# Gates, logits and mixes of four attention heads in one chain per block of rows

**Profiler page.** How to read it: one execution, slowest core, us unless ns; L and a number is a source line. 1 busy time by engine, 2 the same in 40 slices (tenths; PEclk the granted TensorE clock), 3 DMA queues, 4 the chain that set the end, 5 groups by cost and what they waited for, 6 DMA issues and landing times.

```text
span 2948.0 us, 36755 instructions
## 1 busy us (share of the span) xinstructions
PE 2272.2 (77%) x11735; PEld 1203.6 (41%) x11735; DVE 1923.8 (65%) x3186; ACT 1729.2 (59%) x4070; POOL 1594.0 (54%) x1630
## 2 busy tenths in 40 slices
PE   0025858898888988788787888898888888888886
PEld 0012424444444544344343444444444454445442
DVE  6988668766876587675766668785764455544451
ACT  0004437665676566565665757676576666766683
POOL 6674477774667457464555536767366645650000
PEclk9999658978797678887788888887798787989796
DMA  4446455564556545454345554556545544453110
GB/s 98 94 103 130 93 124 118 114 138 120 105 112 135 117 90 120 105 127 105 80 112 106 123 122 93 112 115 129 105 95 114 128 97 97 96 104 91 39 32 15
DMA packets 203217, 305.97 MB, mean 104 GB/s; under 512 B 44593, under 2 KB 103410, under 8 KB 203026
## 3 DMA queue, kind: packets, MB, share of 16 engines
q0 software_dynamic: 51200, 104.96, 24.3%
q1 hardware_dynamic: 151826, 198.68, 23.4%
HBM read 239.47 MB, written 62.95 MB: 103 GB/s over the span
## 4 chain that ended last, share of the span: by engine, by line
PE 51%; DVE 22%; ACT 13%; issue 9%; DMA 4%; SPq 1%; ACTq 0%; DVEq 0%
PE PVO L809 10%; PE G L793 8%; PE MX L766 8%; DVE mx L992 7%; ACT MX L613 6%; PE PVO L708 4%; DVE top L938 4%; DVE score L940 3%; DMA q_st<-mrow 3%; PE G L751 3%; ACT probs L603 3%; PE G L832 2%; PE G L838 2%; PE G L819 2%; PE MX L773 2%
## 5 line engine op out<-in xcount | busy, mean ns | idle before, releaser
L500 POOL DMA_INDIRECT fetched<-table,index x1600 | 1583.0, 989 | 1037.4 <-DVE agg L958 489.6
L992 DVE TENSOR_REDUCE mx<-MX 128x1 fp32r<-128x640 f32 (+6 forms) x704 | 719.9, 1026 | 574.0 <-PE MX L773 567.8
L603 ACT ACTIVATE probs<-G 128x512 f32<-128x512 f32 (+1 forms) x1216 | 682.5, 577 | 575.9 <-PE G L796 328.8
L613 ACT ACTIVATE MX<-MX,mx 128x128 f32<-128x128 f32 (+7 forms) x1024 | 732.0, 718 | 173.7 <-DVE mx L992 169.4
L793 PE MATMUL G<-q_st,k_st 97*128 97x512 f32 (+3 forms) x1536 | 649.7, 469 | 105.4 <-DMA q_st<-mrow 43.1
L766 PE MATMUL MX<-k_st,q_st 96*128 96x512 f32 (+3 forms) x1536 | 556.6, 450 | 159.8 <-ACT MX L613 121.9
L708 PE MATMUL PVO<-still 128*128 128x256 bf16 x1391 | 408.8, 294 | 0.0
L766 PEld LDWEIGHTS MX<-k_st,q_st 96*128 96x128 f32 x1536 | 302.1, 232 | 251.3 <-ACT MX L613 164.7
L809 PE MATMUL PVO<-probs,v_sb 128*32 128x512 f32 (+3 forms) x3072 | 402.7, 603 | 0.1
L793 PEld LDWEIGHTS G<-q_st,k_st 97*128 97x128 f32 x1536 | 313.7, 223 | 212.2 <-DMA q_st<-mrow 56.8
L938 DVE MAX8 top<-score 128x8 f32<-128x1024 f32 x256 | 312.6, 1221 | 2.5
(11 more groups left out here) (145 smaller groups left out, 2055.0 us busy)
## 6 DMA issues: line engine op xcount, KB each, us to landing
q_st<-q_cols SPq DMA_DIRECT2D x192, 256.0 KB
adj_t<-in_adj SPq DMA_DIRECT2D x64, 512.0 KB, 4.2
q_cols<-q_hl SPq DMA_DIRECT2D x64, 512.0 KB, 3.6
fetched<-table,index POOLq DMA_INDIRECT x1600
rep<-sx_cols SPq DMA_DIRECT2D x256, 64.0 KB
k_st<-sx_cols SPq DMA_DIRECT2D x192, 64.0 KB
sx_cols<-sx_hl SPq DMA_DIRECT2D x16, 512.0 KB, 4.6
xa<-in_x SPq DMA_DIRECT2D x8, 512.0 KB, 10.7
```

Source lines behind the costliest of these rows:

```text
L500: pool.indirect_dma_start(fetched[k % 2][:, r, :], None, table[k // T][:, :], bass.IndirectOffsetOnAxis(ap=index[:, k % IDX, r:r + 1], axi ...
L603: act.activation(probs[k % NP][:, 0:ne * w], gbank("score", k)[:, 0:ne * w], ACT.Exp)\
L613: last = act.activation(MX[k % 2][:, base:base + n_cols], MX[k % 2][:, base:base + n_cols], ACT.Exp, bias=mx[j % 2][:, e, t:t + 1].bitcast ...
L992: dve.tensor_reduce(mx[j % 2][:, e0:e0 + ne, t], src, AX.X, ALU.max, negate=True).then_inc(mx_dve, 1)
```

**Starting point.**

| | before |
|---|---|
| median of 3 runs | 2963.05 us (2953.15 to 2970.89) |
| profiled execution | 2949.78 us, span 2948.0 us |
| TensorE (PE) busy | 2272.2 us, 77% |
| VectorE (DVE) busy | 1923.8 us, 65% |
| ScalarE (ACT) busy | 1729.2 us, 59% |
| GpSimd (POOL) busy | 1594.0 us, 54% |
| chain that ended last | PE 51%, DVE 22%, ACT 13%, issue 9%, DMA 4% |

**Task.**

```python
qkv = jnp.einsum('bnest,bntd->bnesd', att, v)
qkv = jnp.where(pad[:, :, None], 0.0, qkv)
out = jnp.transpose(qkv, (0, 1, 3, 2, 4)).reshape(b, nh, s, ne * d)
gs = softmax(jnp.einsum('bnsf,nef->bnse', out, gate_w) + gate_b[None, :, None, :], axis=-1)
mixed = jnp.einsum('bnsed,bnse->bnsd', out.reshape(b, nh, s, ne, d), gs)
resid = sx[jnp.arange(nh), jnp.arange(nh)]
hn = layernorm(mixed + resid, ln_g, ln_b)      # over the 32 channels of a head
```

**Change tried.** The chain from logits to mixes is run once per block for its four heads, with `o_t` in six buffers. The logits come out turned (`lgt`) and are transposed back (`lg_r`). The gates are written twice, at columns 0 to 15 and 32 to 47 of `gr`; after the transpose the second copy becomes the remainder of rounding to fp32r (`gr_lo`), and one fp32r product per head spreads both. `stack` is cut from `centre`, so the mixes come out centred; the residual is centred once per half (`res`, `res_c`) and added on VectorE (`t_yc`). The bias of the graph layer is one product of the block's width. The planned lead of maxima before scores grows from 5 to 6.5 us. Some buffers are merged (`xn` into `xa`, `mixed` to one, `w_in` into `v_sb`).

```diff
-            start[j] = max(end.get(j - 1, 0), begin + need + 5)
+            start[j] = max(end.get(j - 1, 0), begin + need + 6.5)
...
-            for d, name in ((3, "out_o"), (6, "lg"), (6.6, "gate1"), (9.2, "gate_ex"),
-                            (10.5, "gate2"), (12.5, "gr_t"), (13, "gr_c"), (14.7, "gt"), (16.2, "og"),
-                            (18.2, "mix"), (18.7, "mix_c")):
-                at(t + d, name, j)
-        at(end[NH * f + NH - 1] + 21, "mix_store", f)
...
+            at(t + 3, "out_o", j)
+        t = end[NH * f + NH - 1]
+        for d, name in ((6, "lgt"), (6.6, "lgt_c"), (8.4, "lg_r"), (9.2, "gate1"), (12, "gate_ex"), (13, "gate2"),
+                        (15, "gr_t"), (15.5, "gr_c"), (16.8, "gr_lo"), (26.5, "mix"), (27, "mix_c"),
+                        (28, "mix_store")):
+            at(t + d, name, f)
+        for n in range(NH):
+            at(t + 18.2 + 1.8 * n, "gt", NH * f + n)
+            at(t + 19.6 + 1.8 * n, "og", NH * f + n)
...
-        t0 = max(t0 + 42, end[NH * f + NH - 1] + 27, max(ready[r] for r in need_res) + 10)
+        t0 = max(t0 + 42, end[NH * f + NH - 1] + 34, max(ready[r] for r in need_res) + 12)
...
+                elif kind == "res_c":
+                    lo, hi = SPLIT[0][k]
+                    act.wait_ge(res_pe, k + 1)
+                    act.activation(resid[:, lo * P:hi * P], gbank("res", k)[:, 0:(hi - lo) * P], ACT.Copy)\
+                       .then_inc(res_act, 1)
...
+                    mm(ps[:, 0:w], ones_row[:, :], b_gnn[:, 0:w // P, :].rearrange("a t c -> a (t c)"),
+                       start=True, stop=False)
+                    for t in range(w // P):
                         c = slice(t * P, (t + 1) * P)
-                        mm(ps[:, c], xn_t[:, c], w_gnn[:, 0, :], start=True, stop=False)
-                        mm(ps[:, c], agg_t[:, c], w_gnn[:, 1, :], start=False, stop=False)
-                        m = mm(ps[:, c], ones_row[:, :], b_gnn[:, :], start=False, stop=True)
+                        mm(ps[:, c], xn_t[:, c], w_gnn[:, 0, :], start=False, stop=False)
+                        m = mm(ps[:, c], agg_t[:, c], w_gnn[:, 1, :], start=False, stop=t == w // P - 1)
...
+                elif kind == "lgt":
+                    w, ps = width(k), opened(kind, k)
+                    pe.wait_ge(ot_dve, NH * (k + 1))
+                    for n in range(NH):
+                        m = mm(ps[D * n:D * n + D, 0:w], w_gx[:, n, :], o_t[(NH * k + n) % OS][:, 0:w],
+                               start=True, stop=True)
+                    m.then_inc(lgt_pe, 1)
+                elif kind == "lg_r":
+                    ps = opened(kind, k)
+                    pe.wait_ge(lgt_act, k + 1)
+                    for t in range(width(k) // P):
                         c = slice(t * P, (t + 1) * P)
-                        m = mm(ps[:, t * LG:(t + 1) * LG], o_t[:, c], w_gx[:, n, :], start=True, stop=True)
+                        m = pe.transpose(ps[:, c], logits[:, c], ident[:, :])
                     m.then_inc(lg_pe, 1)
...
                 elif kind == "gt":
-                    m = NE * width(JOBS[k][0]) // P
-                    ps = opened("gt", k)
-                    pe.wait_ge(grt_act, k + 1)
-                    for t in range(m // NE):
-                        last = mm(ps[:, t * P:(t + 1) * P], spread[0:m, t, :], gr_t[0:m, :], start=True, stop=True)
-                    last.then_inc(gt_pe, 1)
+                    f, n = JOBS[k]
+                    w, ps = width(f), opened(kind, k)
+                    pe.wait_ge(grl_dve, f + 1)
+                    mm(ps[:, 0:w], spread[:, n, :], gr_hl[:, 0:w], start=True, stop=True).then_inc(gt_pe, 1)
                 elif kind == "mix":
-                    f, n = JOBS[k]
-                    w, ps = width(f), opened("mix", k)
-                    pe.wait_ge(og_dve, k + 1)
-                    mm(ps[D * n:D * n + D, 0:w], stack[:, :], og[:, 0:w], start=True, stop=True).then_inc(mix_pe, 1)
-                elif kind == "t_yc":
-                    b, lo, hi = BLOCKS[k]
                     w, ps = width(k), opened(kind, k)
-                    pe.wait_ge(tail_in, 32 * (k + 1))
-                    for s, (r_lo, r_hi) in zip(res_in, SPLIT[0]):
-                        if r_lo < hi and lo < r_hi:
-                            pe.wait_ge(s, 16 * NH)
-                    mm(ps[:, 0:w], centre[:, :], tm[:, 0:w], start=True, stop=False)
-                    mm(ps[:, 0:w], centre[:, :], resid[:, lo * P:hi * P], start=False, stop=True).then_inc(tail_pe, 1)
+                    pe.wait_ge(og_dve, NH * (k + 1))
+                    for n in range(NH):
+                        m = mm(ps[D * n:D * n + D, 0:w], stack[:, :], o_t[(NH * k + n) % OS][:, 0:w],
+                               start=True, stop=True)
+                    m.then_inc(mix_pe, 1)
+                elif kind == "res":
+                    lo, hi = SPLIT[0][k]
+                    ps = opened(kind, k)
+                    pe.wait_ge(res_in[k], 16 * NH)
+                    mm(ps[:, 0:(hi - lo) * P], centre[:, :], resid[:, lo * P:hi * P], start=True, stop=True)\
+                        .then_inc(res_pe, 1)
...
+                elif kind == "gr_lo":
+                    w = width(k)
+                    dve.wait_ge(grt_act, k + 1)
+                    dve.tensor_tensor(gr_hl[32:48, 0:w], gbank("gr_t", k)[32:48, 0:w], gr_hl[32:48, 0:w].bitcast(F32),
+                                      ALU.subtract).then_inc(grl_dve, 1)
                 elif kind == "og":
                     w = width(JOBS[k][0])
                     dve.wait_ge(gt_pe, k + 1)
-                    wait(dve, mix_pe, k)
-                    dve.wait_ge(ot_dve, k + 1)
-                    dve.tensor_tensor(og[:, 0:w], o_t[:, 0:w], gbank("gt", k)[:, 0:w], ALU.mult).then_inc(og_dve, 1)
+                    dve.tensor_tensor(o_t[k % OS][:, 0:w], o_t[k % OS][:, 0:w], gbank("gt", k)[:, 0:w], ALU.mult)\
+                       .then_inc(og_dve, 1)
+                elif kind == "t_yc":
+                    b, lo, hi = BLOCKS[k]
+                    w = width(k)
+                    dve.wait_ge(tail_in, 32 * (k + 1))
...
+                    dve.tensor_tensor(tyc[:, 0:w], tm[:, 0:w], resid[:, lo * P:hi * P], ALU.add).then_inc(tail_dve, 1)
```

More of the change, by code:

```diff
@@ L115, in build @@
             need = sum(k * cols * 0.00125 + 0.3 for _, _, _, k, cols, _ in units)
-            start[j] = max(end.get(j - 1, 0), begin + need + 5)
-            room = start[j] - 5 - max(begin, start[j] - 5 - 2.5 * need)
+            start[j] = max(end.get(j - 1, 0), begin + need + 6.5)
+            room = start[j] - 6.5 - max(begin, start[j] - 6.5 - 2.5 * need)
             for u in range(len(units)):
-                t = start[j] - 5 - room * (len(units) - u) / len(units)
+                t = start[j] - 6.5 - room * (len(units) - u) / len(units)
                 at(t, "max", max_from[j] + u)
                 at(t + 1.6, "total", max_from[j] + u)
-            at(start[j] - 4.2, "row_t", j)
-            at(start[j] - 3.6, "row_c", j)
-            at(start[j] - 3, "row_in", j)
+            at(start[j] - 5.7, "row_t", j)
+            at(start[j] - 5.1, "row_c", j)
+            at(start[j] - 4.5, "row_in", j)
             at(start[j] + 1, "rep_load", j)
@@ L143, in build @@
     RES_BLOCKS = [f for f in range(NB) if BLOCKS[f][0] < NH]
+    for r, (lo, hi) in enumerate(SPLIT[0]):
+        last = max(ready[f] for f in RES_BLOCKS if BLOCKS[f][1] == lo)
+        at(last + 5, "res", r)
+        at(last + 5.6, "res_c", r)
     t0 = 0
@@ L192, in build @@
         stack = sb("stack", [P, D])
-        spread = sb("spread", [NE * 4, 4, P])
+        spread = sb("spread", [48, NH, P], F32R)
         prio = sb("prio", [P, N])
@@ L243, in build @@
         mx = [sb(f"mx{i}", [P, NE, 4], F32R) for i in range(2)]
-        den = [sb(f"den{i}", [P, 4, NE]) for i in range(3)]
+        den = [sb(f"den{i}", [P, 4, NH, NE]) for i in range(2)]
         mrow = sb("mrow", [NE * 4, P], F32R)
         probs = [sb(f"probs{i}", [P, 512]) for i in range(NP)]
[L247 to L252, removed]
+        OS = 6
+        o_t = [sb(f"o_t{i}", [P, 512]) for i in range(OS)]
+        JT = 4 * NH
+        rden, lg_0, lg, lg_s, lg_e, gs = (sb(k, [P, JT, NE]) for k in ("rden", "lg_0", "lg", "lg_s", "lg_e", "gs"))
+        part_lg = sb("part_lg", [P, JT, NE, NE])
+        g4 = sb("g4", [P, 3, JT])
+        gr = sb("gr", [P, 4, 48])
+        gr_hl = sb("gr_hl", [48, 512], F32R)
+        mixed = sb("mixed", [P, 512])
+        logits = mixed
         tm, tyc, tsq, trs, tfx, tr, tz = (sb("t_" + k, [P, 512]) for k in
@@ L266, in build @@
         consts, masks, w_loaded, zeroed = sem("consts"), sem("masks"), sem("w_loaded"), sem("zeroed")
-        w_ready, w_turn_pe, w_turn_act = sem("w_ready"), sem("w_turn_pe"), sem("w_turn_act")
+        centred, w_ready, w_turn_pe, w_turn_act = sem("centred"), sem("w_ready"), sem("w_turn_pe"), sem("w_turn_act")
```

(108 more changed lines are left out.)

90 lines of the change are left out of this document (42 added, 48 removed).

**After the run.** Faster: a run takes 3.7% less time than it did.

| | before | after |
|---|---|---|
| median | 2958.1 us (4 runs, 2941.89 to 2970.89) | 2838.99 us (4 runs, 2832.14 to 2855.74) |
| profiled execution | 2949.78 us, span 2948.0 us | 2833.02 us, span 2830.9 us |
| TensorE busy | 2272.2 us | 2061.4 us |
| TensorE idle (span less busy) | 675.8 us | 769.5 us |
| VectorE busy | 1923.8 us | 1877.7 us |

The ratio is 0.9625, with a 95% interval of 0.9589 to 0.9661; 2958.1 less 2838.99 is 119 us.

The account below looks back on a forecast made before the run. TensorE was taken to set the pace: 56, 47 and 20 us make 123 us of its work, at 0.84 some 103 us, less 10 at the end, about 93 off 2963: 2870 us, between 2785 and 2930.

Parts of the forecast that it names:

- the spread: Gates' spread per head: one fp32r product of 512 columns replaces eight short fp32 passes; about 56 us of TensorE time go.
- TensorE sets the pace: From 900 to 1200 us: TensorE busy 250.95 of 300 us, so work taken out there shortens nearly everything behind it.
- waiting in between: From 900 to 1200 us: GpSimd, which fetches the neighbours, was said to wait between the other engines' work; no size given.
- The size of the work taken out: Whole kernel: 123 us of TensorE's busy time removed, from gate spread, tail centring and graph-layer bias.
- the turned logits with their transposes: Logits' product in the gate chain, turned round and transposed back: counted as no gain.
- the centring: Tail: mixes need no centring and the residual's part is left twice; about 47 us of TensorE time go.
- the bias: Graph layer: its bias, 33.5 us, becomes one wide product per block; about 20 us go.
- The spread's price: Gates' new fp32r product per head: priced like the scores at 555 ns, 64 times, 36 us in all.
- The share that reaches the end: Whole kernel: at TensorE's middle share of 0.84, some 103 of 123 us would come off the end.
- The way to the other side: Each block: TensorE stands behind VectorE's multiplies 8 us more, 128 us in all; about 3005 us; chance of slower 0.07.
- The end: Last block: all four heads pass the gates after the last head; 10 us taken off the gain.
- VectorE's and ScalarE's small instructions as slack: Gate chain: 16 passes replace 64, so small instructions fall away; counted only as slack against the new chain's waits.

Follow-up runs that it names:

- a second trace: The changed kernel measured again with nothing altered, in a later group: 2829.38 us, ratio 0.9605 to the kernel before.

**Why the prediction was right in its direction, and where it was wrong.**

The forecast was 2870 us, 93 us off the kernel before, and 119 us came off. The main cause of the outcome is TensorE work taken out: its busy time fell from 2272.2 to 2061.4 us, by 211 us, at a mean granted clock that did not rise (0.830 before, 0.818 after). With logits and mixes alone put back to one head after another (101.9 us in these two groups) the kernel took 2893.07 us, 67 to 73 us more; with the spread and the tail's centring put back as well (228.5 us in all) it took 2987.69 us, 1.43% more than the kernel before. That TensorE sets the pace was right, but not alone: GpSimd's fetches of the neighbours had been set aside as waiting in between, and with 13 of 25 rows fetched, which changes the result, the kernel before became 2.0% faster.

- **The size of the work taken out was wrong: 123 us forecast, 206 us measured in five groups of products.** The prediction counted the turned logits with their transposes as no gain and did not count the mixes, whose products stay the same in number and shape. Logits went from 91.9 to 40.7 us (28.6 plus 12.1 for the transposes) and mixes from 81.2 to 28.4, 104 us together. The trace of before could have told it: the sums over v, also with 32 output columns, ran eight records of four experts in 1.06 us, and one head's mixes took 1.02 us for two, both at a granted clock of 1.00. Products of four heads issued together share that time. Of the other terms, the centring gave 47.2 us (47 forecast), the spread 43.9 (56 forecast), and the bias 10.5 (20 forecast; it is two records of 512 columns, 807 ns each on the mean).
- **The spread's price was taken from the wrong clock.** The forecast used the scores' mean of 555 ns per product; the new product took 753. Its shortest record took 491 ns and its median one 792: 53 of the 59 records that the trace lists apart ran at a granted clock of 0.50, the lower of the two levels. Why the chain per block has the lower clock so often, no run takes apart.
- **The share that reaches the end was wrong: 0.84 forecast, 0.55 measured (117 of 211 us in the two spans; of the 206 us in the five groups, 0.58).** TensorE's idle time rose by 94 us, from 675.8 to 769.5 (758.6 in a second trace), and 760.8 us of it are still there with the work put back. So the idle time belongs to the arrangement, not to a TensorE that ran out of work. Among the waits that rose are the spread behind VectorE's q remainder (33.1 us) and behind the gates' remainder (7.6 us), scores behind the multiplies (32.2 us), and the row maxima behind ScalarE (121.9 to 143.7 us); the wait for the gates before their transpose fell from 38.7 to 17.9 us.
- **What the new chain takes back is known only between bounds.** Work put back cost 0.66 to 0.71 us per us of the groups' busy time in both experiments, as part of that time overlaps other groups. By that price, an estimate, the 206 us would have been worth about 136 to 146, and the new chain takes some 17 to 27 of them back. By TensorE's own busy time the work put back came out at the end about one for one (155.7 us, and 157.9 in the span), and by that the new chain takes all of the 94 us back. The runs do not settle which account is nearer.
- **The way to the other side was partly there.** The prediction named TensorE standing behind VectorE's multiplies, as the spread products share three banks with the scores, for 8 us more per block; three waits of this kind in the changed kernel (33.1, 7.6 and 32.2 us) sum to 72.9 us, 4.6 us per block, too little to turn the result. The 3005 us that it gave for this case do not add up: 128 us on top of 2870 are 2998, as the 10 us of the end are in the 2870 already.
- **The end was charged 8 us too much.** From the last head's `o_t` to VectorE's last instruction the kernel before took 47.4 us (2897.42 to 2944.86) and the one after 49.0 (2779.13 to 2828.16), 1.6 us more, where 10 had been taken off. The chain of four heads at once is about as long as that of one.
- **VectorE's and ScalarE's small instructions as slack:** with VectorE's busy time put back to 1920.6 us the changed kernel stood at 0.9686 of the kernel before, against 0.9605 and 0.9625 without, in overlapping intervals. No gain from them is shown. ScalarE's part was not tried alone.
- **The longer lead of the maxima was left out of the forecast.** Taken back in the changed kernel it cost 27 to 33 us (ratio 0.9716); put alone into the kernel before it cost 1.03%. It pays only together with the chain per block.
- **Neighbour fetches as the reason for the lost share** were tried and fell: with 13 of 25 rows fetched both kernels became faster, to 0.9348 and 0.9800, and their distance, 111 to 119 us with all rows, became 132 us, a growth within the intervals.

The two large misses, too little work taken out and too much of it carried to the end, worked against each other by luck, so the time was nearer to the forecast than its terms. What stays open is how the 94 us of idle time split between the chain per block and its place in the order, and how much of them is a loss: no run moved that chain alone.

**What to carry to other kernels.**

Before counting a batched product as unchanged, look at its output columns: where they are a quarter of the array, four products issued together took the time of one here (1.97 us for four heads, 1.89 us for one, at the same clock), and by the run that undid it, this was worth more than half the gain. Price TensorE's work by putting known work back (0.7 us per us of a group's busy time here, since groups overlap; about one for one of the engine's own busy time), not by its busy share. Take a product's time from records at the clock that its new place will have. And check a shift in a fixed order in the kernel that it is meant for: the same 1.5 us of lead gave about 30 us with one chain per block and cost about 30 with one per head.

**What had not been expected of the hardware.**

A kernel with less busy time on TensorE, VectorE and ScalarE was the slower one: with logits and mixes one head after another, the spread in fp32 and the tail's centring put back into the changed kernel, the three were busy for 2223.5, 1868.9 and 1690.6 us, in the kernel before for 2272.2, 1923.8 and 1729.2, and it took 1.43% longer. In the Trainium skill, "Perfetto Trace Analysis", section Identifying the Most-Contended Engine, matmul busy time is called a poor measure of how close a kernel is to its limit, because matmuls are pipelined. These two runs agree only in so far as busy time does not put them in order; how far either is from its limit they do not show.

The same fp32 spread with 48 rows of weights instead of 16, written as four products of 128 columns, took 125.4 us where it had taken 91.2, and the rows are not the reason. The shortest and the longest record were the same (269 and 578 ns before, 272 and 579 with 48 rows); the median went from 271 to 417 ns. Read at the granted clock of their own stretch, the eight records of a head took 1.15 and 1.16 us at 1.00 (medians), and 2.04 and 2.07 us at 0.50; 19 of 64 heads ran at the lower level before, 52 of the 59 that the trace lists apart with the chain per block.
